# Layer 0 of a graph network: direction components applied after the matrices, three blocks of 128 to a product

### What is the reference?

```python
msg_s = (s_n @ Ws_src)[src] + (s_n @ Ws_dst)[dst]; msg_v = ...          # per edge, 64 and 32 x 3
w1 = rbf @ W_rbf
# _cg_tp(s, v, y0, y1, w_ss, w_sv, w_vs, w_vv0, w_vv1):
out_s = concat([w_ss * s * y0, w_vv0 * dot(v, y1) / SQRT3])              # 64 + 32
out_v = concat([(w_sv * s)[:, :, None] * y1[:, None, :],                 # 64 x 3
                w_vs * v * y0, w_vv1 * cross(v, y1) / SQRT2])            # 32 x 3, 32 x 3
m1_s, m1_v = _cg_tp(msg_s, msg_v, y0, y1, *split(w1))
a = sum(leaky(m1_s @ W_alpha) * alpha_dot)                               # 4 heads
alpha = softmax of a over the edges of a destination
val_s = m1_s @ Ws_val
val_v = einsum('ecx,cd->edx', m1_v, Wv_val) * sigmoid(val_s @ Wg)
m2_s, m2_v = _cg_tp(sigmoid(val_s), val_v, y0, y1, w2_ss, w2_sv, w2_vs, w2_vv0, w2_vv1)
h = concat([m2_s @ Ws_vlin, m2_v @ Wv_vlin])                             # 4 heads x (16 + 8 x 3)
agg = segment_sum(alpha * h, dst)                                        # then projected, added, normed
```

### Which lines change?

The columns that would be multiplied by a direction component stay without it: a product becomes three blocks of 128 (scalars times weights, vectors times weights, cross and dot), and `values` and `heads` have three matmuls a tile, not four, into new weight layouts. Column 12 of a record now holds the squared length of the direction, made in the set-up by three GpSimd operations. Behind the first matrices `gates` reads four blocks, `dots2` takes four terms, and behind the heads `spread_over_axes` makes the three components, which enter the sums by a second matmul for each tile. The twelve ScalarE operations at `product_scalar` go; `weights_scaled` and `scaled_by_y0` come. Half the logits' mask moves from VectorE (`spread`) to ScalarE (`masked`, eight operations with `masked(*c, 0)` and `masked(*c, 1)`), and `higher_half` joins them. `values` moves from the end of the step of b to the first half of the step of c. `inputs_turned` waits for `gated` and `dlt_ready`, as it shares banks with what they read.

```diff
--- before
+++ after
-            pE, pW, pB, pT, pV, pX = BK[0], BK[1], BK[2], [BK[3], BK[4]], BK[5], BK[6]
-            pH, pG, pS = BK[7][:, 0:328], BK[2][:, 320:328], BK[7][:, 336:500]
...
+            pO, pP = BK[0][:, 0:256], BK[0][:, 256:512]
+            pW, pV, pS, pX = BK[1], BK[5][:, 0:320], BK[5][:, 320:484], BK[6]
+            pB, pG, pE = BK[2], BK[2][:, 320:328], BK[2][:, 384:512]
+            pT, pH = [BK[3], BK[4]], BK[7][:, 0:392]
...
+            gated_v = second[:, :, 384:512].rearrange("p g (j c) -> p g j c", j=4)
+            hw0 = ACC[:, 16400:16400 + 2 * G * 196].rearrange("p (u g h f) -> p u g h f", u=2, g=G, h=4)
+            qv = vsv.rearrange("p u g f -> p (u g f)")[:, 0:2 * G * 96].rearrange("p (u g h f) -> p u g h f",
+                                                                                 u=2, g=G, h=4)
+            dots2 = hw.rearrange("p u g f -> p (u g f)")[:, 0:G * 128].rearrange("p (g j c) -> p g j c", g=G, j=4)
...
+                    def weights_scaled(i, u):
+                        ac.wait_ge(w_ready.h, w_ready.done(i, u))
+                        for g in range(G):
+                            c = slice(224 * g + 64, 224 * g + 160)
+                            last = nc.scalar.activation(pW[:, c], pW[:, c], ACT.Copy, scale=rec[:, u % 4, g, 2:3])
+                        last.then_inc(w_scaled.h, 1)
+                    def squashed(i, u):
+                        ac.wait_ge(val_ready.h, val_ready.done(i, u))
+                        ac.wait_ge(leak.h, leak.free(i, u, 1))
+                        nc.scalar.activation(lk[:, :, :], pVv[:, :, 0:64], ACT.Copy, scale=0.2)
+                        nc.scalar.activation(th[:, u % 2], pVv[:, :, 64:160], ACT.Tanh, scale=0.5)\
+                            .then_inc(gate_step.h, 1)
+                    def scalars(i, u):
+                        ac.wait_ge(gate_step.h, gate_step.done(i, u))
+                        ac.wait_ge(t2.h, t2.free(i, u, 1))
+                        nc.scalar.activation(second[:, :, 320:384], th[:, u % 2, :, 0:64], ACT.Copy, bias=1.0)\
+                            .then_inc(vs_ready.h, 1)
+                    def scaled_by_y0(i, u):
+                        ac.wait_ge(vs_ready.h, vs_ready.done(i, u))
+                        ac.wait_ge(gated.h, gated.done(i, u))
+                        for g in range(G):
+                            last = nc.scalar.activation(second[:, g, 128:320], second[:, g, 320:512], ACT.Copy,
+                                                        scale=rec[:, u % 4, g, 2:3])
+                        last.then_inc(y_scaled.h, 1)
...
+                    def masked(i, u, g):
+                        if g == 0:
+                            ac.wait_ge(minus_ready.h, minus_ready.done(i, u))
+                            ac.wait_ge(leak.h, leak.done(i, u))
+                            ac.wait_ge(xm_t.h, xm_t.free(i, u, 1))
+                        for h in range(4):
+                            last = nc.scalar.activation(xm[:, g, h, :], mb[:, u % 2, g, :], ACT.Identity,
+                                                        bias=a4[:, u % 2, g, h:h + 1])
+                        if g == G - 1:
+                            last.then_inc(xm_made.h, 1)
+                    def inputs_copied(i, u):
+                        ac.wait_ge(turned.h, turned.done(i, u))
+                        nc.scalar.activation(efT[0:32, u % 2, :], pE[0:32, :], ACT.Copy)
+                        ac.wait_ge(mg_ready.h, mg_ready.free(i, u, 4))
+                        nc.scalar.activation(ohT[:, u % 4].rearrange("p g e -> p (g e)"), pO, ACT.Copy)\
+                            .then_inc(copied.h, 1)
...
                     def step(at):
                         a, b, c, d, e = at
+                        if b:
+                            weights_scaled(*b)
                         if d:
                             copy_product(*d, t2, t2c, h_ready, mT2)
                         if b:
...
+                            minus(*b)
+                        if c:
+                            squashed(*c)
+                            scalars(*c)
+                        if d:
+                            exponents(*d)
+                        if c:
+                            masked(*c, 0)
+                            scaled_by_y0(*c)
                         if a:
...
+                            inputs_copied(*a)
                         if c:
...
+                            masked(*c, 1)
                         if b:
                             copy_product(*b, t1, t1c, val_ready, mT1)
-                        if c:
...
-                        for k in range(4):
-                            lo = product_columns(k)
+                        for k in range(3):
                             last = nc.tensor.transpose(pT[g][:, 128 * k:128 * k + 128],
-                                                       tp[:, slot, g, lo:lo + 128], ident[:, :])
+                                                       tp[:, slot, g, 128 * k:128 * k + 128], ident[:, :])
...
-                        hd = pHv[:, g, :].rearrange("p (h f) -> p h f", h=4)
-                        nc.tensor.matmul(hd[:, :, 0:16], mT2[:, g, 0:128], W["svlin0"][:, :], start=True, stop=True)
-                        for k in range(3):
-                            last = nc.tensor.matmul(hd[:, :, 16 + 8 * k:24 + 8 * k],
-                                                    mT2[:, g, 128 * k + 128:128 * k + 256],
-                                                    W["vvlin0"][:, :], start=True, stop=True)
+                        hd = pHv[:, g]
+                        nc.tensor.matmul(hd[:, :, 1:49], mT2[:, g, 0:128], W["hd0a"][:, :], start=True, stop=False)
+                        nc.tensor.matmul(hd[:, :, 1:33], mT2[:, g, 128:256], W["hd0b"][:, :], start=False, stop=False)
+                        last = nc.tensor.matmul(hd[:, :, 33:49], mT2[:, g, 256:384], W["hd0c"][:, :],
+                                                start=False, stop=True)
...
-                        nc.tensor.matmul(pV[:, 256 * g:256 * g + 160], mT1[:, g, 0:128],
-                                         W["alpha0"][:, :], start=True, stop=True)
-                        for k in range(3):
-                            last = nc.tensor.matmul(pV[:, 256 * g + 160 + 32 * k:256 * g + 192 + 32 * k],
-                                                    mT1[:, g, 128 * k + 128:128 * k + 256],
-                                                    W["val0"][:, :], start=True, stop=True)
+                        nc.tensor.matmul(pVv[:, g, :], mT1[:, g, 256:384], W["alpha0"][:, :], start=True, stop=True)
+                        nc.tensor.matmul(pPv[:, g, 0:4:3, :], mT1[:, g, 0:128], W["val0b"][:, :], start=True, stop=True)
+                        last = nc.tensor.matmul(pPv[:, g, 1:3, :], mT1[:, g, 128:256], W["val0c"][:, :],
+                                                start=True, stop=True)
...
-                            last = nc.tensor.matmul(pS, oh[:, u % 4, g, :], hw[:, u % 2, g, :],
-                                                    start=g == 0, stop=g == G - 1)
+                            nc.tensor.matmul(pS, oh[:, u % 4, g, :], hw0[:, u % 2, g, :, 0:41], start=g == 0, stop=False)
+                            last = nc.tensor.matmul(pSv[:, :, 17:41], oh[:, u % 4, g, :], qv[:, u % 2, g],
+                                                    start=False, stop=g == G - 1)
...
+                    def inputs_turned(i, u, inner):
+                        c, d = inner
+                        if c:
+                            pe.wait_ge(gated.h, gated.done(*c))
+                        if d:
+                            pe.wait_ge(dlt_ready.h, dlt_ready.done(*d))
...
-                            product_turned(*d, 0, 1, tp2_ready, axes2, t2, t1c, c)
-                            product_turned(*d, 1, 1, tp2_ready, axes2, t2, t1c, c)
+                            product_turned(*d, 0, 1, tp2_ready, t2, t1c, c)
+                            product_turned(*d, 1, 1, tp2_ready, t2, t1c, c)
+                        if c:
+                            values(*c, 0)
+                            values(*c, 1)
+                        if d:
                             maxima_spread(*d)
-                        if a:
-                            inputs_turned(*a)
-                        if d:
                             heads(*d, 0)
                             heads(*d, 1)
+                        if a:
+                            inputs_turned(*a, (c, d))
                         if b:
-                            product_turned(*b, 0, 0, tp1_ready, axes1, t1, t2c, d)
-                            product_turned(*b, 1, 0, tp1_ready, axes1, t1, t2c, d)
+                            product_turned(*b, 0, 0, tp1_ready, t1, t2c, d)
+                            product_turned(*b, 1, 0, tp1_ready, t1, t2c, d)
                         if a:
-                            destinations(*a, d)
```

(114 more changed lines are left out.)

308 lines of the change are left out of this document (129 added, 179 removed).

### What did one profiled run look like?

The page is one execution under the profiler, slowest core; times in us unless marked ns, Lnnn a source line. Parts: engine busy times, 40 slices in busy tenths (PEclk is TensorE's granted clock), DMA queues, the critical chain, the costliest instruction groups (busy, mean ns, idle before and its releaser), DMA issues. The chain is left out here.

```text
span 10096.7 us, 241651 instructions
## 1 busy us (share of the span) xinstructions
PE 8966.6 (89%) x47028; PEld 6291.0 (62%) x47029; DVE 8746.5 (87%) x31527; ACT 6984.0 (69%) x26312; POOL 6587.6 (65%) x9554
## 2 busy tenths in 40 slices
PE   7664399999999999999988999987899998999997
PEld 3323388888888888888875444446444446444445
DVE  8883399999999999999988999993688876999995
ACT  0002288888888888888866666663799986777774
POOL 4777777777777777777544666660577763666661
PEclk9885699999999999999989999995899998999996
DMA  6333222222222222222114444451233353444443
GB/s 246 106 111 116 57 37 37 37 37 37 38 37 37 36 37 37 37 37 36 21 15 105 94 94 95 94 89 31 62 71 71 71 62 85 94 95 94 95 93 55
DMA packets 1478208, 692.09 MB, mean 69 GB/s; under 512 B 1258638, under 2 KB 1349706, under 8 KB 1477962
## 3 DMA queue, kind: packets, MB, share of 16 engines
q0 software_dynamic: 219136, 411.56, 17.0%
q1 hardware_dynamic: 1245736, 274.26, 14.4%
q10 hardware_dynamic: 13218, 4.99, 0.2%
HBM read 515.04 MB, written 171.77 MB: 68 GB/s over the span
## 5 line engine op out<-in xcount | busy, mean ns | idle before, releaser
L1074 PE MATMUL bank<-tp,oh 128*128 128x480 f32 (+1 forms) x2640 | 1266.2, 561 | 152.4 <-DVE tp L1152 126.0
L990 POOL DMA_INDIRECT shared<-table,vsv x990 | 1006.1, 1016 | 552.2 <-issue 212.2
L990 POOL DMA_INDIRECT shared<-table,hw x990 | 988.3, 998 | 536.7 <-issue 230.4
L1066 PE MATMUL bank<-w_fc,hT 128*128 128x448 f32 x2640 | 1221.4, 544 | 3.1 <-ACT hT L1008 3.1
L838 POOL DMA_INDIRECT rec_dst<-ACC x784 | 802.1, 1023 | 356.4 <-issue 246.4
L1691 POOL DMA_INDIRECT gat<-table,rec x880 | 887.9, 1009 | 220.9 <-issue 201.4
L1727 ACT ACTIVATE shared<-bank 128x512 f32<-128x512 f32 x1760 | 943.1, 586 | 124.0 <-PE bank L1802 119.7
L1678 POOL DMA_INDIRECT rec_src<-ACC x784 | 838.5, 1070 | 203.0 <-issue 188.3
L1802 PE MATMUL bank<-ident,tp 128*128 128x128 f32 x7040 | 933.0, 276 | 3.0 <-ACT tp L869 2.0
L990 POOL DMA_INDIRECT shared<-table,msg x660 | 659.7, 1000 | 352.4 <-issue 155.0
L1060 PEld LDWEIGHTS bank<-efT,w_fc 128*128 128x128 f32 x2640 | 454.5, 189 | 662.8 <-ACT efT L1003 590.3
(11 more groups left out here) (295 smaller groups left out, 26039.2 us busy)
## 6 DMA issues: line engine op xcount, KB each, us to landing
rec_dst<-tp SPq DMA_DIRECT2D x44, 900.0 KB, 24.5
ACC<-in_attrs SPq DMA_DIRECT2D x56, 637.0 KB, 5.2
rec_src<-tp SPq DMA_DIRECT2D x44, 730.0 KB, 7.8
ACC<-in_attrs SPq DMA_DIRECT2D x196, 130.0 KB
shared<-table,vsv POOLq DMA_INDIRECT x990
shared<-table,hw POOLq DMA_INDIRECT x990
gat<-table,rec POOLq DMA_INDIRECT x880
rec_dst<-ACC POOLq DMA_INDIRECT x784
```

Source lines behind the costliest of these rows:

```text
L990: nc.gpsimd.indirect_dma_start(out=gatx[:, u % 4, g, 0:L.row], out_offset=None, in_=tables[L.n][:, :], in_offset=IOff(ap=heads[u][:, g, L. ...
L1066: nc.tensor.matmul(pW[u % 2][:, 0:448], hT[:, u % 2, :], fc2[:, :], start=True, stop=True)\
L1074: done = nc.tensor.matmul(pS[u % 4][:, 0:TW], oh[:, u % 4, g, :], products[u % 4][:, g, 64:64 + TW], start=g == 0, stop=g == G - 1)
```

### What were the times without the change?

| what | value |
|---|---|
| median of three executions | 10082.24 us |
| profiled execution: its own time, its span | 10098.39 us, 10096.7 us |
| busy over the span: PE, DVE, ACT, POOL | 89%, 87%, 69%, 65% |
| busy 3000 to 4000 us (layer 0): PE, DVE, ACT, POOL | 975, 961, 861, 781 us |
| granted TensorE clock 3000 to 4000 us; 5600 us to the end | 1.00; 0.94 |

### What was expected?

The prediction took one closed chain of 10.0 us round each step of layer 0 to bound the changed kernel; 440 times 0.8 us is 350 us more, set-up adds a few, giving 10410 us, range 9990 to 10600.

### Faster or slower?

Change in run time: +2.9%.

The changed kernel takes 10378.31 us (median of four executions, 10371.92 to 10385.34), the kernel before 10087.02 us beside it. The ratio is 1.0291, with a 95% interval of 1.0275 to 1.0306: slower by 291 us. The profiled execution has a span of 10370.8 us.

The account below looks back on a forecast made before the run.

Parts of the forecast that it names:

- what the change takes away: Layer 0's step: TensorE 69 to 61 instructions, VectorE 37 to some 30, ScalarE a fifth less; by work alone 8.5 us.
- the other side: Layer 0's chain overlaps or the pipeline absorbs it: step 8.5 to 8.7 us, ending at 9830 us; faster, chance 0.2.
- one closed chain: In layer 0's step, dependent work from transposed logits round to the joining maximum takes 10.0 us, longer than any engine's work.
- The bound before: Layer 0's loop before the change is bound by throughput, TensorE busy 975 us in 1000, VectorE 961; step 9.2 us.
- The chain's terms: Layer 0's step: TensorE 3.9, squashing 0.5, VectorE 1.3, mask 2.5, scalings and copies 1.0, joining maximum 0.67 us; 10.0 with hops.
- hops: Hand-overs between engines in layer 0's step, such as ScalarE taking up a TensorE result after 0.04 us; included in 10.0 us.
- Where the free time lies: In layer 0's loop, the free time of all engines lies inside the 10.0 us chain.
- the new place of the matmuls behind the first product: In layer 0, these matmuls now run in the same step as leaky logits, mask and maxima, closing the 10.0 us chain.

### Why the prediction came out

The prediction was 10410 us, slower, with a range of 9990 to 10600; measured were 10378.3 us against 10087.0 us before, 2.9% slower. Its mechanism held, with three misses beside it: what the change takes away, how much room VectorE had, and how far the other side could go.

**The main cause, shown.** The kernel became slower because the new order puts one closed chain of dependent work into every step of layer 0, longer than any engine's work. Layer 0's loop went from 9.20 to 9.83 us a step on average and from 4063 to 4340 us in all, although TensorE's busy time per step fell from 8.96 to 8.41 us and ScalarE's from 7.93 to 6.99. The chain in an ordinary step: transposed logits, sums, transposes and values on TensorE (3.72 us), the two operations behind the values on ScalarE (0.53), from the leaky term to the logits on VectorE (1.18), half the mask, scalings, copies and the other half on ScalarE (3.59), the joining maximum on VectorE with its hand-over to the next transposed logits (0.75). That is 9.77 us, the whole step. Two idle copies put into ScalarE's stretch of it cost 182 us, the same two copies where ScalarE waits cost 3 us; taking four instructions out of TensorE's stretch gave 169 us back, and moving two scalings out from between the halves of the mask, with no work removed, gave 141 us back.

**The bound before.** I read the loop before as bound by throughput, TensorE at 975 us and VectorE at 961 us in 1000. No run tested that. It agrees with how little either waited there: the longest wait of VectorE was 21.7 us in 1000, and it was for its own message.

```profile
DVE t_sv L1942 <- DVE msg L2020: 21.7, 108, 0.3
```

Perfetto Trace Analysis in the Trainium skill, section Identifying the Most-Contended Engine, has one optimize the engine with the highest occupancy first, and for VectorE and ScalarE takes occupancy as a fair measure of how close they are to their peak. Here occupancy alone would have misled: in this stretch every engine was less occupied than before, and the kernel was slower. The section Optimization Strategy of the same page of the Trainium skill has one look for the gaps between an engine's slices and for what ends them. This trace bears that out: what ended VectorE's gaps at the leaky term and at the joining maximum led round the chain.

**The chain's terms.** The prediction added the chain from mean instruction times, as 3.9, 0.5, 1.3, 3.5 and 0.7 us with hops, 10.0 in all; the pieces measured 3.72, 0.53, 1.18, 3.59 and 0.75. TensorE's 30 instructions at a mean of 0.13 us were too dear by 0.18 us, since that mean also holds the wide instructions (two of 448 columns a step), and the six on VectorE by 0.12 us. The other way, it had no term for every fourth step, in which TensorE's stretch is 0.23 us longer. It forecast 328 us, from 0.8 us more a step; measured are 0.63 us a step on average, 277 us, and 291 us in all by the medians.

**What the change takes away.** Here the prediction missed. It said that every busy engine loses work and ScalarE a fifth. TensorE's 61 instructions and VectorE's 30 came out (6208 and 3051 in the 101.7 steps of 1000 us). But ScalarE lost 12%, GpSimd gained 6% (7.19 to 7.64 us a step, 0.20 of it from its product with four terms), and VectorE lost nothing worth the name, 8.84 to 8.83 us, since its fewer operations are wider: the sum over four terms of 256 columns takes 0.60 us, the joining maximum 0.69. About 0.2 us of VectorE's are a copy of six columns that ends with GpSimd's operation beside it (below). Perfetto Trace Analysis in the Trainium skill says in its section Optimizing Scalar/DVE Operations that grouping into larger operations can raise throughput when the engine is saturated. Hardly any such gain shows here: seven instructions fewer a step and 0.01 us less.

**Where the free time lies.** The prediction said that the free time of all engines lies inside the chain. For ScalarE and TensorE this holds. For VectorE it holds only by a little: its own row of operations reaches the joining maximum 0.24 us before the mask does. So shortening ScalarE's part by 0.69 us gave only 0.33 us, and putting half the mask back on VectorE, which shortens ScalarE's part by 1.2 us and lengthens VectorE's by 0.4, made the kernel 77 us slower.

**The other side.** The prediction priced the strongest way to a faster kernel at 8.5 to 8.7 us a step, by TensorE's and GpSimd's work, which ends at 9830 us. VectorE's 8.83 us of busy time alone forbid that. By my estimate a step of 8.83 us in place of 9.20 ends at some 9925 us, so this bound was set too low, even without the chain.

**What stays open.** The prediction blamed the new place of the matmuls behind the first product. With them back at the end of TensorE's step, and the operations behind them, the scalars and the scalings moved too, the kernel took 10381 us, no less than the changed kernel: the sums then stood behind these matmuls, VectorE's one-hot rows waited 0.47 us a step for the sums, and a closed chain through them was again as long as the step, 9.83 us. A layout in which both are out of the way was not tried, since they share a bank and the one-hot rows have four buffers. That these matmuls' 1.4 us lie on the chain is shown by the timeline; that their move alone cost the 291 us is not shown.

### What carries over to other kernels?

When a change moves a producer into the same pipeline step as its consumers, walk once round the step and add every dependent piece in engine order, before counting what was saved: where that sum is longer than the busiest engine's work, it is the new step time. An engine at 70% busy can still be full at one place; an idle operation put there and then elsewhere tells the two apart in one comparison. Before shortening one engine's piece, look how long the next engine waits there, as that bounds the gain: a wait of 0.24 us, with the 0.08 us by which operations overlap where nothing waits, allowed 0.33 us of 0.69 here. And take a step's time as an average over many, not from one: one step of four was 0.24 us longer than its neighbours.

### What was not expected of the hardware?

VectorE's copy of six columns took 0.36 us. The row of its line (count: shortest, median, longest ns) and the two operations around one instance:

```profile
L2078 DVE COPY held_y<-rec x440: 157/362/367, 1209.7 to 5527.0; 128x6 f32<-128x6 f32 x147
```

```profile
3010.69 0.89 POOL L902 TENSOR_TENSOR hw<-tp,rec 128x128 f32<-128x128 f32 x2
...
3011.24 0.36 DVE L2078 COPY held_y<-rec 128x6 f32<-128x6 f32 x1
```

This copy starts at 3011.24 and ends at 3011.60 us, as GpSimd's product of two operations ends at 3011.58 us. Of the 440 copies 439 end so, 24 to 30 ns behind an operation of GpSimd on its tiles. The one that does not ran while GpSimd only issued an indirect transfer, and it is the shortest, 157 ns:

```profile
1468.52 1.03 POOL L1718 DMA_INDIRECT rec_src<-ACC  x1 [0.17 <-issue]
1468.57 0.16 DVE L2078 COPY held_y<-rec 128x6 f32<-128x6 f32 x1
```

So the copy costs VectorE about 0.2 us a step beside GpSimd. The page SBUF — State Buffer in the Trainium skill, section Who interferes with whom, says that a VectorE copy can enter a mode that takes the port pair shared with GpSimd, and that whoever comes second then waits for the whole instruction. The trace agrees, 362 against 157 ns and the common end; no run moved the copy away from GpSimd's product.

ScalarE's plain copies of 128 columns follow each other by 0.20 us, but the mask's operations of the same size, which add a bias per partition, by 0.29 to 0.31 us (four in 1.28 us).

The page PSUM — Partial Sum Buffer in the Trainium skill, section PSUM bank collisions raise a hardware error, says that two engines must not be in one bank and quadrant of partitions at the same time. No run here shows such a collision; it is why squashing waits for the sums in the run with the values at the end, and the change's two new waits of TensorE ahead of the inputs guard banks 0 and 2 in the same way.
